# Attention with a bias on one Trainium2 core: the output of the last query tile is transposed and summed in quarters while rows still run

## The chip, the cores and the metric

One Trainium2 chip, one of its cores. The metric is the device time of one execution in microseconds; the median of several executions is compared. TensorE (PE) multiplies, VectorE (DVE), ScalarE (ACT) and GpSimd (POOL) work elementwise, SyncE (SP) issues most of the transfers. The engines run on their own and wait for each other by semaphores.

## The reference

Causal attention with layer norms at both ends and a residual. Two batches of 2,048 tokens of 512 features, 16 heads of 64 with one key and value head for all, a bias per head, and one extra key and value from `cond`.

```python
xn = layernorm(x, g_in)
q = (xn @ Wq).reshape(b, n, H, DH).transpose(0, 2, 1, 3) * scale
kv = xn @ Wkv
k, v = (kv[..., :DH], kv[..., DH:])        # one null key and value ahead of them
sim = jnp.einsum('bhid,bjd->bhij', q, k) + bias
sim = jnp.where(causal_mask, neg, sim)
sim = jnp.where(mask_p[:, None, None, :], sim, neg)
attn = jax.nn.softmax(sim, axis=-1)
out = jnp.einsum('bhij,bjd->bhid', attn, v)
out = out.transpose(0, 2, 1, 3).reshape(b, n, INNER) @ Wo
return x + layernorm(out, g_out)
```

## The kernel before, in words

The queries are cut into 16 tiles `t` of 128 (`QT`). A tile has 32 rows (`STEPS`): a row is one head and one batch, with keys up to 128 (t + 1). Row 0 to 31 of a tile are heads 0 to 15, both batches in turn. Eight rows (`BODY`) are four heads of both batches, one of the four quarters (`TURNS`) of a tile. A row is worked in steps of 512 keys; from tile 8 on its first 512 keys are turned by DMA transposes, as the last step of the row, the others by TensorE. In the last tiles a row has four steps.

What a row does: `scores` (L705) makes 512 columns at a time in one of two score banks `sp`; VectorE (`add_bias`, L1114) adds the bias and keeps the minimum; ACT (`exp`, L829) takes the exponential of the whole row, 2 us for 2,048 keys; POOL (`split`, L561) splits the 512 keys for the DMA transposes; TensorE transposes the rest (`turn_p`, L718) into one of three `tp` banks, ACT writes the high half `pth` (`p_high`), VectorE the low half `ptl` (`p_low`), and `times_v` (L729) multiplies both with the values into `op`. Every product of the kernel is made of float16 halves: high by high, high by low, low by high. ACT copies `op` to `att` after four rows (`take_o`, L853). For each quarter POOL then finishes four heads: `null_shifts`, ACT's `null_weights`, `denominators` and `normalise` (L536), which adds the null value and multiplies with the inverse sum.

Beside the rows run small units, one after the other through a bank of their own (`tp` bank 3 from tile 4 on): x, q, k and v of the next tile, and `att` (four transposes of 128 by 128) and `out` (24 matmuls of 256 columns, half a batch of `att @ Wo`) of the tile before. Each is evacuated by ACT (high half: `ath`, or `y`) and VectorE (low half: `atl`, or the moments `yhalf`), and the next unit starts when VectorE has freed the bank. `BESIDE` (L304) gives their order and L321 to L337 spread them over the steps of a tile by their `COST`. In the last tile only the 112 pieces of tile 14's `att` and `out` are left, from row 10 to row 30.

On each engine the order is the program's. ACT does at a step: `p_high` of three steps ahead, the exponentials that are due, `null_weights`, `take_o`, and then the small units that end at this step.

Each `y` tile is then normalised: `y_std` on POOL, `norm_y` on VectorE, `rows_out` on POOL (times `g_out`, plus the residual `xres`), and stored. In tile 15 `rows_out` of tile 14 and all of `att` and `out` of tile 15 stand behind the last row, as eight units in a line (`for kind, i in EPILOGUE`, L776), with the ending of the last rows in `last_rows` (L1066).

```python
for kind, i in EPILOGUE:
    other(QT - 1, kind, i, 0, COST[kind])
```

## Time and profile before

| | us |
|---|---|
| median of 3 executions | 2010.2 (2007.47 to 2012.87) |
| the profiled execution | 2013.89 |
| its span | 2012.2 |
| PE busy | 1767.5 (88%) |
| DVE busy | 1660.1 (83%) |
| ACT busy | 1408.9 (70%) |
| POOL busy | 890.3 (44%) |

The span runs from the first to the last recorded event of the execution; 1.7 us of its time lie around it. Busy shares are averages over tiles of different width. "L637" is a line of the kernel; `tp`, `ath` and so on are its tiles, the output ahead of the arrow and the inputs behind it. Where a time stands after a bracket and an arrow, it is idle time of the engine and what ended it. The chain of waits goes back from the last event to whatever released each step.

### The profile page before, as it was taken

How to read it: one execution, taken by the hardware profiler on the slowest of the kernel's cores; microseconds unless marked ns; L12 is line 12 of the kernel's file. 1: busy time of each engine (PE TensorE's matmuls, PEld its weight loads, DVE VectorE, ACT ScalarE, POOL GpSimd, SP SyncE). 2: the span in 40 equal slices, each digit the busy share in tenths (PEclk: the TensorE clock that was granted, in tenths of full speed). 3: DMA queues.
4: the chain of work that ended last, by engine and by line, in shares of the span. 5: the costliest groups of instructions: out<-in, count | busy, mean ns of one | idle time of the engine just before them, and what ended most of it. 6: DMA issues, size and time to landing. Idle time of an engine off the chain costs nothing.

```text
span 2012.2 us, 60418 instructions
## 1 busy us (share of the span) xinstructions
PE 1767.5 (88%) x22976; PEld 1389.3 (69%) x22976; DVE 1660.1 (83%) x4353; ACT 1408.9 (70%) x3085; POOL 890.3 (44%) x1264
## 2 busy tenths in 40 slices
PE   0679998889999988988998998899999999999995
PEld 0567786777777766666776776666766777776774
DVE  6788887888888977778888887888888888889893
ACT  1477786667777767677776776677777777777771
POOL 4044433222322226665665555454554444445443
PEclk9899999999999999999999999999999999999997
DMA  3123232222323227868778676666557556667741
GB/s 119 35 70 97 74 112 77 76 90 79 97 88 106 85 64 164 148 145 187 152 167 170 151 163 149 158 150 148 142 139 184 140 131 172 143 150 173 161 112 42
DMA packets 324736, 251.97 MB, mean 125 GB/s; under 512 B 276193, under 2 KB 282849, under 8 KB 321378
## 3 DMA queue, kind: packets, MB, share of 16 engines
q1 hardware_dynamic: 322448, 239.39, 48.2%
q10 hardware_dynamic: 2002, 8.73, 2.2%
q8 instruction: 184, 3.01, 0.6%
q14 instruction: 102, 0.84, 0.1%
HBM read 164.18 MB, written 8.39 MB: 86 GB/s over the span
## 4 chain that ended last, share of the span: by engine, by line
PE 57%; DVE 18%; issue 8%; ACT 8%; DMA 3%; POOL 0%; DVEq 0%; SPq 0%; POOLq 0%; ACTq 0%
PE tp L637 15%; PE tp L725 13%; PE sp L713 8%; PE sp L715 8%; DVE ps L1141 7%; PE op L749 4%; PE op L753 4%; PE op L751 4%; DVE ptl L928 4%; ACT ps L839 3%; DMA pt<-hl 2%; ACT pth L793 2%; DVE qa L928 2%; DVE atl L928 1%; ACT qa L793 1%
## 5 line engine op out<-in xcount | busy, mean ns | idle before, releaser
L793 ACT ACTIVATE pth<-tp 128x512 f16<-128x512 f32 (+3 forms) x1024 | 524.9, 515 | 354.7 <-PE tp L725 347.8
L928 DVE SCALAR_TENSOR_TENSOR ptl<-tp,pth 128x512 f16<-128x512 f32 (+3 forms) x1024 | 598.7, 585 | 5.5 <-ACT pth L793 5.2
L1141 DVE CUSTOM_DVE_ANT_0 ps<-sp,bs,rowmin 128x512 f32<-128x512 f32 (+3 forms) x768 | 495.7, 645 | 111.2 <-PE sp L715 85.4
L725 PE MATMUL tp<-ident,ps 128*128 128x128 f32 x3328 | 552.7, 280 | 23.1 <-DVE ptl L928 16.5
L713 PE MATMUL sp<-k,qa 128*128 128x512 f16 (+3 forms) x1280 | 451.3, 353 | 40.9 <-DVE rowmin L1141 33.6
L715 PE MATMUL sp<-k,qb 65*128 65x512 f16 (+3 forms) x1280 | 452.6, 354 | 0.0
L839 ACT ACTIVATE ps<-ps,lifted 128x1152 f32<-128x1152 f32 (+7 forms) x256 | 417.4, 1631 | 8.3
L749 PEld LDWEIGHTS op<-v,pth 128*128 128x128 f16 x3328 | 311.3, 99 | 153.7 <-DVE ptl L928 70.2
L725 PEld LDWEIGHTS tp<-ident,ps 128*128 128x128 f32 x3328 | 384.7, 143 | 44.2 <-DVE ptl L928 29.7
L749 PE MATMUL op<-v,pth 128*128 128x64 f16 x3328 | 405.2, 194 | 1.4 <-DVE ptl L928 1.3
L1141 DVE CUSTOM_DVE_ANT_0 ps<-sp,bs,nsn 128x512 f32<-128x512 f32 (+3 forms) x512 | 355.4, 694 | 61.9 <-issue 30.5
L753 PE MATMUL op<-v,ptl 128*128 128x64 f16 x3328 | 401.9, 194 | 0.0
L751 PE MATMUL op<-v,pth 128*128 128x64 f16 x3328 | 401.2, 193 | 0.0
L570 POOL CAST hl<-ps 128x512 f16<-128x512 f32 x256 | 156.7, 612 | 530.6 <-ACT ps L839 523.1
L751 PEld LDWEIGHTS op<-v,pth 128*128 128x128 f16 x3328 | 305.1, 99 | 85.4 <-issue 4.1
L571 POOL TENSOR_TENSOR hl<-ps,hl 128x512 f16<-128x512 f32 x256 | 297.4, 1162 | 21.1
L753 PEld LDWEIGHTS op<-v,ptl 128*128 128x128 f16 x3328 | 302.4, 98 | 0.0
L839 ACT ACTIVATE ps<-ps,rowmin 128x128 f32<-128x128 f32 (+7 forms) x256 | 197.7, 772 | 5.8 <-DVE rowmin L1141 5.8
L637 PE MATMUL tp<-xth,wqh 128*128 128x256 f16 x512 | 145.2, 284 | 56.3 <-DVE qa L928 22.3
L713 PEld LDWEIGHTS sp<-k,qa 128*128 128x128 f16 x1280 | 127.2, 99 | 72.6 <-DVE rowmin L1141 59.8
L637 PE MATMUL tp<-woh,ath 128*128 128x256 f16 x512 | 143.8, 281 | 32.7 <-DVE atl L928 31.3
L928 DVE SCALAR_TENSOR_TENSOR qa<-tp,qa 64x256 f16<-64x256 f32 x256 | 108.3, 423 | 61.7 <-ACT qa L793 58.1
(129 smaller groups left out, 3172.7 us busy)
## 6 DMA issues: line engine op xcount, KB each, us to landing
bs<-in_fside_16xSxS SPq DMA_DIRECT2D x16, 1024.0 KB, 6.1
bs<-in_fside_16xSxS SPq DMA_DIRECT2D x16, 960.0 KB, 5.2
bs<-in_fside_16xSxS SPq DMA_DIRECT2D x16, 896.0 KB, 4.8
bs<-in_fside_16xSxS SPq DMA_DIRECT2D x16, 832.0 KB, 5.1
bs<-in_fside_16xSxS SPq DMA_DIRECT2D x16, 768.0 KB, 4.6
bs<-in_fside_16xSxS SPq DMA_DIRECT2D x16, 704.0 KB, 4.8
bs<-in_fside_16xSxS SPq DMA_DIRECT2D x16, 640.0 KB, 4.5
bs<-in_fside_16xSxS SPq DMA_DIRECT2D x16, 576.0 KB, 4.7
```

The lines of the kernel that those rows point to most:

```text
L571: nc.gpsimd.tensor_tensor(low, p, high, ALU.subtract).then_inc(split_ready, 1)
L637: ins = nc.tensor.matmul(dst, a, m, start=i == 0, stop=i == len(pairs) - 1, skip_group_check=True)
L713: nc.tensor.matmul(dst, qa[:, t % 2, h, b, :], k1[:, b, a:e], start=True, stop=False, skip_group_check=True)
L715: nc.tensor.matmul(dst, qb[0:DH + 1, t % 2, h, b, :], k2[0:DH + 1, b, a:e], start=False, stop=True, skip_group_check=True).then_inc(scores ...
L725: ins = nc.tensor.transpose(tp[:, unit_slot(n), i * P:(i + 1) * P], ps[:, row % ROWS, kb * P:(kb + 1) * P], ident[:, :])
L749: nc.tensor.matmul(dst, ph[:, a], v[:, kb, b, 0, :], start=at == 0 and i == 0, stop=False, skip_group_check=True)
L751: nc.tensor.matmul(dst, ph[:, a], v[:, kb, b, 1, :], start=False, stop=False, skip_group_check=True)
L753: ins = nc.tensor.matmul(dst, pl[:, a], v[:, kb, b, 0, :], start=False, stop=last and kb == keys(step)[-1], skip_group_check=True)
L793: return nc.scalar.activation(dst, src, ACT.Copy, scale=scale)
L839: nc.scalar.activation(ps[:, row % ROWS, 0:(t + 1) * P], ps[:, row % ROWS, 0:(t + 1) * P], ACT.Exp, bias=most, scale=-1.0, accum_out=rsum[ ...
L928: return nc.vector.scalar_tensor_tensor(out=dst, in0=src, scalar=scale, in1=hi_half, op0=ALU.mult, op1=ALU.subtract)
L1141: nc.vector.tensor_tensor_reduce(ps[:, row % ROWS, a:e], sp[:, q % SP, 0:e - a], bias_row(t, h, a, e), -1.0, least, ALU.add, ALU.min, rowm ...
```

## The change

1. `att` units take the four heads of a quarter for both batches, in place of eight heads of one batch, and each waits for its own quarter alone. In `BESIDE` all four stand ahead of `out` 0.
2. In tile 15 the units of tile 14 stand in rows 9 to 23 in place of 10 to 30. `att` 0 and 1 of tile 15 stand in rows 25 and 26.
3. The last tile's output is summed over 512 columns at a time in two banks, batch 0 in `tp` bank 3 and batch 1 in a score bank (`last_out`), 48 matmuls of 512 columns in place of 96 of 256. For batch 1 the first 12 stand two steps apart among the last rows, the other 36 behind them, in an order by quarters.
4. `null_weights` of the last quarter stands on ACT directly behind the last exponential. The last quarter is normalised by VectorE in two halves (`last_heads`). `y_std`, `norm_y` and `rows_out` of tile 14 stand ahead of the end of the last tile.
5. `last_rows` reads the sums from PSUM: moments of 512 columns, one pass (y - mean) * g_out, one pass times the deviation plus residual. Each batch is stored on its own, and the residual is loaded ahead of tile 14's store.

```diff
@@ -120,3 +120,2 @@
-        rows_of = [y] * (QT - 1) + [xin]
...
@@ -222,2 +223,4 @@
+        NORMAL_STEPS = sum((2 if turned(t) else 3) * TURNS for t in range(QT)) - 1
+
         def bias_slots(t):
@@ -304,3 +307,3 @@
         BESIDE = [("x", 0), ("x", 1)] + [("q", i) for i in range(8)] + [
-            ("att", 0), ("k", 0), ("att", 1), ("v", 0), ("out", 0), ("att", 2), ("out", 1), ("att", 3), ("out", 2),
+            ("att", 0), ("k", 0), ("att", 1), ("v", 0), ("att", 2), ("att", 3), ("out", 0), ("out", 1), ("out", 2),
             ("out", 3)]
@@ -320,4 +323,4 @@
             theirs.sort(key=lambda e: BESIDE.index(e[1:]))
-            start_at = first_step[STEPS * t + (0 if t + 1 < QT else 10)]
-            end_at = first_step[STEPS * t + STEPS - 2]
+            start_at = first_step[STEPS * t + (0 if t + 1 < QT else 9)]
+            end_at = first_step[STEPS * t + (STEPS - 2 if t + 1 < QT else 23)]
             total, before = sum(COST[e[1]] for e in theirs), 0
@@ -348,6 +351,12 @@
         apart_unit = unit_of[APART_FROM]
-        for e in EPILOGUE:
-            apart.add((QT - 1, *e))
-            number[(QT - 1, *e)] = sides
+        for i in range(TURNS):
+            apart.add((QT - 1, "att", i))
+            number[QT - 1, "att", i] = sides
             sides += 1
+            if i < 2:
+                beside[first_step[ROWS_ALL - 7 + i]].append(((QT - 1, "att", i), 0, COST["att"]))
+        scored = max(step for step in pieces_at if pieces_at[step])
+        EARLY = {scored + 2 * k + 2: k for k in range(4)}
+        assert max(EARLY) < len(steps)
+        last_sp = (len(pieces) - 2) % SP
         assert all(number[e] < apart_unit for e in number if e not in apart)
@@ -360,2 +369,4 @@
+            if (t, kind, i) == (QT - 1, "att", TURNS - 1):
+                return 0
             return APART if (t, kind, i) in apart else unit_slot(number[t, kind, i])
@@ -404,3 +415,3 @@
             def store(t):
-                eng.dma_start(out[:, t * P:(t + 1) * P, :].rearrange("b p d -> p b d"), rows_of[t][:, :, :]
+                eng.dma_start(out[:, t * P:(t + 1) * P, :].rearrange("b p d -> p b d"), y[:, :, :]
                               ).then_inc(y_out, 16)
@@ -450,7 +461,8 @@
             eng.wait_ge(y_ready, B * (QT - 1))
-            store(QT - 2)
             load_residual(QT - 1)
-            eng.wait_ge(y_ready, B * QT)
-            store(QT - 1)
-            eng.wait_ge(y_out, 16 * QT)
+            store(QT - 2)
+            for b in range(B):
+                eng.wait_ge(y_ready, B * (QT - 1) + b + 1)
+                eng.dma_start(out[b, (QT - 1) * P:QT * P, :], xin[:, b, :]).then_inc(y_out, 16)
+            eng.wait_ge(y_out, 16 * (QT - 1 + B))
@@ -485,3 +497,6 @@
-                eng.wait_ge(is_free(t, "out", 2 * b + 1), number[t, "out", 2 * b + 1] + 1)
+                if t < QT - 1:
+                    eng.wait_ge(is_free(t, "out", 2 * b + 1), number[t, "out", 2 * b + 1] + 1)
+                else:
+                    eng.wait_ge(last_stats, b + 1)
                 inverse_std(yst if t < QT - 1 else yst[:, b:b + 1, :], sc[:, 8:9]).then_inc(ystd_ready, 1)
@@ -613,7 +628,9 @@
                         x_std(t + 2)
-                if t > 0:
+                    if t == QT - 1 and r == STEPS - 4:
+                        y_std(t - 1)
+                    if t == QT - 1 and r == STEPS - 2:
+                        rows_out(t - 1)
+                if 0 < t < QT - 1:
                     y_std(t - 1)
             denominators(QT - 1, TURNS - 1)
-            normalise(QT - 1, TURNS - 1)
-            rows_out(QT - 2)
             for b in range(B):
@@ -684,9 +701,8 @@
                 elif kind == "att":
-                    if i == 0 and lo == 0:
-
-                        eng.wait_ge(att_ready, TURNS * (t + 1))
-                    rows = att[:, t % 2, :, :, :].rearrange("p b h d -> p (b h d)")
+                    if lo == 0:
+                        eng.wait_ge(att_ready, TURNS * t + i + 1)
                     for c in range(lo, hi):
-                        at = (GROUP * i + c) * P
-                        ins = nc.tensor.transpose(dst[:, c * P:(c + 1) * P], rows[:, at:at + P], ident[:, :])
+                        rows = att[:, t % 2, c // 2, 4 * i + 2 * (c % 2):4 * i + 2 * (c % 2) + 2, :]
+                        ins = nc.tensor.transpose(dst[:, c * P:(c + 1) * P], rows.rearrange("p h d -> p (h d)"),
+                                                  ident[:, :])
                 else:
@@ -694,4 +710,4 @@
                     b, cols = i // 2, slice(i % 2 * D // 2, (i % 2 + 1) * D // 2)
-                    if lo == 0:
-                        eng.wait_ge(is_free(t, "att", 2 * b + 1), number[t, "att", 2 * b + 1] + 1)
+                    if i == 0 and lo == 0:
+                        eng.wait_ge(is_free(t, "att", TURNS - 1), number[t, "att", TURNS - 1] + 1)
                         if t == 0 and i == 0:
@@ -704,2 +720,10 @@
+            def last_out(b, lo, hi):
+
+                ins = products(sp[:, last_sp, :] if b else tp[:, APART, :],
+                               [(a[:, b, c, :], w[:, c, :])
+                                for c in range(CO) for a, w in ((ath, woh), (ath, wol), (atl, woh))], 3 * lo, 3 * hi)
+                if hi == CO:
+                    ins.then_inc(last_full, 1)
+
             def scores(q):
@@ -775,4 +799,16 @@
                     other(t, kind, i, lo, hi)
-            for kind, i in EPILOGUE:
-                other(QT - 1, kind, i, 0, COST[kind])
+                if step in EARLY:
+                    if EARLY[step] == 0:
+                        eng.wait_ge(biased, pieces[-2][3] + 1)
+                        eng.wait_ge(side_free, number[QT - 1, "att", 1] + 1)
+                    last_out(1, EARLY[step], EARLY[step] + 1)
+            other(QT - 1, "att", 2, 0, COST["att"])
+            eng.wait_ge(side_free, number[QT - 1, "att", 2] + 1)
+            last_out(0, 0, 6)
+            last_out(1, 4, 6)
+            eng.wait_ge(unit_free, units)
+            other(QT - 1, "att", 3, 0, COST["att"])
+            eng.wait_ge(side_free, number[QT - 1, "att", 3] + 1)
+            for b in range(B):
+                last_out(b, 6, CO)
@@ -802,3 +838,3 @@
                     eng.dma_start(qb[0:DH, t % 2, :, :, :], qa[0:DH, t % 2, :, :, :]).then_inc(qb_in, 16)
-                if kind == "out" and 0 < t < QT - 1:
+                if kind == "out" and t > 0:
@@ -817,6 +853,5 @@
                 elif kind == "att":
-                    c0 = GROUP * (i % 2)
-                    ins = high(ath[:, i // 2, c0:c0 + GROUP, :], src.rearrange("p (c q) -> p c q", c=GROUP))
+                    ins = high(ath[:, :, 2 * i:2 * i + 2, :], src.rearrange("p (b c q) -> p b c q", b=B, c=2))
                 else:
-                    ins = high(rows_of[t][:, i // 2, i % 2 * D // 2:(i % 2 + 1) * D // 2], src[:, 0:D // 2])
+                    ins = high(y[:, i // 2, i % 2 * D // 2:(i % 2 + 1) * D // 2], src[:, 0:D // 2])
                 ins.then_inc(is_high(t, kind, i), 1)
@@ -899,2 +934,4 @@
                     next_row += 1
+                    if next_row == ROWS_ALL:
+                        null_weights(QT - 1, TURNS - 1)
                 if step < 0:
@@ -902,3 +939,3 @@
                 row, at = steps[step]
-                if row % BODY == BODY - 1 and at == per_row(tile_of(row)) - 1:
+                if row % BODY == BODY - 1 and at == per_row(tile_of(row)) - 1 and row < ROWS_ALL - 1:
                     null_weights(*divmod(row // BODY, TURNS))
@@ -912,5 +949,5 @@
                         other(*e)
+            other(QT - 1, "att", 2)
             take_o(quads)
-            for kind, i in EPILOGUE:
-                other(QT - 1, kind, i)
+            other(QT - 1, "att", 3)
@@ -1065,11 +1102,29 @@
+            def last_heads(half):
+
+                heads = slice(H - 4 + 2 * half, H - 2 + 2 * half)
+                o, its = att[:, (QT - 1) % 2, :, heads, :], slice(2 * half, 2 * half + 2)
+                if half == 0:
+                    eng.wait_ge(normal_step, NORMAL_STEPS)
+                eng.wait_ge(o_out, ROWS_ALL // 4 - 1 + half)
+                link(nc.vector.tensor_tensor(o, o, nullv[:, :, its, :], ALU.add))
+                ins = nc.vector.tensor_tensor(o, o, den[:, :, its].unsqueeze(3).broadcast_to([P, B, 2, DH]), ALU.mult)
+                if half == 1:
+                    ins.then_inc(att_ready, 1)
+
             def last_rows(b):
-                rows = rows_of[QT - 1][:, b, :]
+                y32 = sp[:, last_sp, :] if b else tp[:, APART, :]
+                rows = xin[:, b, :]
+                eng.wait_ge(last_full, b + 1)
+                link(nc.vector.bn_stats(st[:, b, 0:6], y32))
+                link(nc.vector.bn_aggr(yst[:, b, :], st[:, b, 0:6]))
+                stand(eng, last_stats)
+                link(nc.vector.scalar_tensor_tensor(
+                    out=rows, in0=y32, scalar=yst[:, b, 0:1], in1=gout[:, :], op0=ALU.subtract, op1=ALU.mult))
                 eng.wait_ge(ystd_ready, QT + b)
-                link(norm_rows(rows, b, yst))
-                link(nc.vector.tensor_tensor(rows, rows, gout[:, :], ALU.mult))
                 if b == 0:
                     eng.wait_ge(xres_in, 16 * QT)
-                nc.vector.tensor_tensor(rows, rows, xres[:, b, :], ALU.add).then_inc(y_ready, 1)
+                nc.vector.scalar_tensor_tensor(out=rows, in0=rows, scalar=yst[:, b, 1:2], in1=xres[:, b, :],
+                                               op0=ALU.mult, op1=ALU.add).then_inc(y_ready, 1)
@@ -1097,5 +1152,4 @@
                 elif kind == "att":
-                    c0 = GROUP * (i % 2)
-                    ins = low(atl[:, i // 2, c0:c0 + GROUP, :], src.rearrange("p (c q) -> p c q", c=GROUP),
-                              ath[:, i // 2, c0:c0 + GROUP, :])
+                    ins = low(atl[:, :, 2 * i:2 * i + 2, :], src.rearrange("p (b c q) -> p b c q", b=B, c=2),
+                              ath[:, :, 2 * i:2 * i + 2, :])
                 else:
@@ -1180,2 +1234,4 @@
                         norm_y(t - 2)
+                    if row == ROWS_ALL - 3:
+                        norm_y(QT - 2)
                     if r == 16 and t + 2 < QT:
@@ -1196,8 +1252,10 @@
                         other(*e)
-            norm_y(QT - 2)
+            other(QT - 1, "att", 2)
             inverses(TURNS * QT)
-            for kind, i in EPILOGUE:
-                other(QT - 1, kind, i)
-                if kind == "out" and i % 2 == 1:
-                    last_rows(i // 2)
+            eng.wait_ge(inverse_ready, TURNS * QT)
+            for half in range(2):
+                last_heads(half)
+            other(QT - 1, "att", 3)
+            for b in range(B):
+                last_rows(b)
```

Three places show the order. The first is ACT at the last row of the program: `lifted` and `ps` are its exponential, `pn` the null weights, `pth` the high halves. Before:

```order
L836 ACTIVATE lifted<-rowmin,powers 128x1 [waits biased]
L839 ACTIVATE ps,rsum<-ps,lifted 128x2048 [waits lifts]
L793 ACTIVATE pth<-tp 128x512 [waits pv_done,unit_full] x2
L793 ACTIVATE y<-tp 128x256 [waits side_full,y_out]
L793 ACTIVATE pth<-tp 128x512 [waits pv_done,unit_full] x4
L827 ACTIVATE pn<-pn 128x2x4 [waits null_shift]
L793 ACTIVATE att<-op 128x128 [waits pv_done]
L793 ACTIVATE att<-op 128x128
L793 ACTIVATE ath<-tp 128x512 [waits side_full] x2
```

and with the change:

```order
L871 ACTIVATE lifted<-rowmin,powers 128x1 [waits biased]
L874 ACTIVATE ps,rsum<-ps,lifted 128x2048 [waits lifts]
L862 ACTIVATE pn<-pn 128x2x4 [waits null_shift]
L829 ACTIVATE pth<-tp 128x512 [waits pv_done,unit_full] x6
L829 ACTIVATE ath<-tp 128x2x256 [waits side_full]
L829 ACTIVATE att<-op 128x128 [waits pv_done]
L829 ACTIVATE att<-op 128x128
L829 ACTIVATE ath<-tp 128x2x256 [waits side_full]
```

`pn` has moved ahead of the six last copies, the copy of `y` out of them, and `ath` of a whole epilogue has become two.

The second is POOL from `pn`, the shift of the null weights behind the last row's split, on (`yst` is the deviation of tile 14's rows, `y` those rows). Before:

```order
L507 TENSOR_TENSOR pn<-lifted,nsn 128x2x4 [waits lifts]
L545 TENSOR_TENSOR att<-att,nullv 128x2x256 [waits normal_step,o_out]
L549 TENSOR_TENSOR att<-att,den 128x2x256 [waits normal_step,inverse_ready]
L477 TENSOR_SCALAR yst<-yst,sc 128x2 [waits side_free]
L478 TENSOR_TENSOR yst<-yst,powers 128x2 [waits pool_link]
L523 TENSOR_TENSOR den<-pn,rsum 128x8 [waits att_ready,null_p]
L532 TENSOR_TENSOR nullv<-pn,nv 128x512
L545 TENSOR_TENSOR att<-att,nullv 128x2x256 [waits normal_step,o_out]
L549 TENSOR_TENSOR att<-att,den 128x2x256 [waits normal_step,inverse_ready]
L556 TENSOR_TENSOR y<-y,gout 128x512 [waits yn_ready]
L559 TENSOR_TENSOR y<-y,xres 128x512 [waits xres_in,pool_link]
```

and with the change:

```order
L522 TENSOR_TENSOR pn<-lifted,nsn 128x2x4 [waits lifts]
L560 TENSOR_TENSOR att<-att,nullv 128x2x256 [waits normal_step,o_out]
L564 TENSOR_TENSOR att<-att,den 128x2x256 [waits normal_step,inverse_ready]
L571 TENSOR_TENSOR y<-y,gout 128x512 [waits yn_ready]
L574 TENSOR_TENSOR y<-y,xres 128x512 [waits xres_in,pool_link]
L571 TENSOR_TENSOR y<-y,gout 128x512
L574 TENSOR_TENSOR y<-y,xres 128x512 [waits pool_link]
L538 TENSOR_TENSOR den<-pn,rsum 128x8 [waits att_ready,null_p]
L547 TENSOR_TENSOR nullv<-pn,nv 128x512
```

The four operations on `y` stand ahead of `den` and `nullv`, the last `att` pair has left POOL, and the two `yst` rows now stand ahead of the last split.

The third is TensorE behind the last row, with the change:

```order
L706 MATMUL tp<-ident,att 128x128 [waits att_ready,side_free]
L706 MATMUL tp<-ident,att 128x128 x3
L654 MATMUL tp<-woh,ath 128x512 [waits side_free]
L654 MATMUL tp<-wol,ath 128x512
L654 MATMUL tp<-woh,atl 128x512
...
L654 MATMUL sp<-woh,ath 128x512
...
L706 MATMUL tp<-ident,att 128x128 [waits att_ready,side_free,unit_free]
L706 MATMUL tp<-ident,att 128x128 x3
L654 MATMUL tp<-woh,ath 128x512 [waits side_free]
...
L654 MATMUL sp<-woh,ath 128x512
```

In place of `att` units and 96 matmuls of 256 columns each behind a wait for the bank, two hand-overs are left.

## Rows read from the trace of the kernel before

**Rows 1.** The page, its first line: the span.

```profile
span 2012.2 us, 60418 instructions
```

**Rows 2.** Chain that ended last, 1880 us to the end: start us, us, what.

```profile
1897.13 0.22 PE sp L715
...
1968.03 0.70 DVE ptl L928
1969.69 0.46 ACT att L793 x2
1970.30 1.49 POOL att L545
...
1973.18 0.88 PE tp L691 x4
1974.08 0.61 ACT ath L793
1974.71 0.70 DVE atl L928
...
1978.07 5.29 PE tp L637 x24
...
1995.81 5.18 PE tp L637 x24
...
2001.92 2.81 PE tp L637 x24
...
2005.64 0.22 DVE yst L1106
...
2006.91 0.56 DVE xin L1053
...
2008.22 0.69 DVE xin L1074
```

**Rows 3.** Timeline of ACT, the exponentials of five rows of the last tile.

```profile
1855.37 2.00 ACT L839 ACTIVATE ps<-ps,lifted 128x2048 f32<-128x2048 f32 x1
...
1860.15 2.01 ACT L839 ACTIVATE ps<-ps,lifted 128x2048 f32<-128x2048 f32 x1
...
1892.62 2.00 ACT L839 ACTIVATE ps<-ps,lifted 128x2048 f32<-128x2048 f32 x1
...
1899.37 2.01 ACT L839 ACTIVATE ps<-ps,lifted 128x2048 f32<-128x2048 f32 x1
...
1904.48 2.01 ACT L839 ACTIVATE ps<-ps,lifted 128x2048 f32<-128x2048 f32 x1
```

**Rows 4.** Waits from 1856 to 1962 us: us in total, times, longest.

```profile
PE tp L637 <- DVE atl L928: 3.7, 3, 1.2
```

**Rows 5.** Timeline of ACT at the last row's exponential.

```profile
1960.89 2.00 ACT L839 ACTIVATE ps<-ps,lifted 128x2048 f32<-128x2048 f32 x1
...
1962.90 1.06 ACT L793 ACTIVATE pth<-tp 128x512 f16<-128x512 f32 x2
```

**Rows 6.** Timeline of POOL from there on.

```profile
1964.99 0.21 POOL L507 TENSOR_TENSOR pn<-lifted,nsn 128x8 f32<-128x8 f32 x1
...
1972.99 1.27 POOL L556 TENSOR_TENSOR y<-y,gout 128x512 f32<-128x512 f32 x1
...
1976.90 1.27 POOL L559 TENSOR_TENSOR y<-y,xres 128x512 f32<-128x512 f32 x1
```

**Rows 7.** Windows of 2 us of the tail: busy us, granted clock, DMA.

```profile
1974.00:1976.00 2.00, 0.59 (x4) 0.55 (x4) 0.69 (x1) 0.60 (x1) 1.92 (x3) 0.50 0.00 0
...
2002.00:2004.00 2.00, 2.00 (x19) 1.80 (x20) 0.00 (x0) 0.00 (x0) 0.00 (x0) 1.00 0.00 0
```

**Rows 8.** DMA issues of the program: KB each, us to landing.

```profile
out<-xin SPq DMA_DIRECT2D x1, 512.0 KB, 2.8
...
bs<-in_fside_16xSxS SPq DMA_DIRECT2D x16, 256.0 KB, 3.1
```

**Rows 9.** Line 1043, moments of 512 columns: ns min/median/max.

```profile
L1043 DVE BATCH_NORM_STATS2 st<-xin x8: 660/672/690, 1083.4 to 1556.4; 128x6 f32<-128x512 f32 x8
```

More of the change, by code:

```diff
@@ L186, in cond_attention @@
         y_ready = sem("y_ready")
+        last_full = sem("last_full")
+        last_stats = sem("last_stats")
         def stand(eng, passed):
```

2 lines of the change are left out of this document (1 added, 1 removed).

## Prediction

> **What bounds the kernel now.** I began with the page: one profiled execution of 2013.9 us, span 2012.2 us [rows 1], 3.7 us above the median of the runs (2010.2 us). I work out differences against that execution and take them off the median. The chain of waits then shows two regimes. Through the rows the chain is a matmul, a copy, a matmul, with TensorE all but full. After the last product with the values, which frees ACT's copy at 1969.69 us, everything is a single file of hand-overs to the end of the span [rows 2]: 1.49 us and one more operation on POOL, transposes, `ath`, `atl`, then four groups of 24 matmuls of 256 columns, each followed by its copies, and the normalisation of the last row block. That file is 2012.2 - 1969.7 = 42.5 us, and nothing else runs beside it. The change is aimed there, so this is where I read most.
>
> The second thing to read is the pace of the last tile. The exponentials on ACT mark the rows: 4.78 us apart where no side work stands (1855.37 to 1860.15), 5.11 us with it (1899.37 to 1904.48), and 6.75 us where an `att` unit is handed on (1892.62 to 1899.37) [rows 3]. Three such rows occur, and three waits of TensorE for `atl` lie in them [rows 4].
>
> **The tail, part by part.** From the last product on, the new order is: transposes of `att` 2, 24 matmuls of 512 columns, transposes of `att` 3, 6 matmuls for batch 0, 6 for batch 1, two row endings, two stores.
>
> - A hand-over transposes, `ath`, `atl` takes 1975.45 - 1973.18 = 2.27 us [rows 2], measured at the half clock; the four transposes take 0.88 us of it and would take 0.44 at the full one. So 1.83 us. It comes twice: 3.7 us. `att` 2 is ready before it is wanted, since POOL's second product on it ends before the two last products with the values.
> - A matmul of 512 columns costs 0.22 us at full clock [rows 2] (the score at 1897.13). 24 of them: 5.3 us. Then 6 for batch 0: 1.3 us. The other 6 lie beside batch 0's ending.
> - An ending: moments of 512 columns 0.67 us [rows 9], aggregation 0.22, from there to the first use of the deviation 2006.91 - 2005.86 = 1.05 us of POOL, which now covers the first of the two passes, then the second pass 0.69 [rows 2]. With the links 2.75 us, twice, since VectorE does them one after the other: 5.5 us. How a pass that reads PSUM compares is not in the trace; `ptl`, which reads PSUM too, took 0.70 for 512 columns, so I take the same. It is covered by POOL's 1.05 anyway.
> - The last store. 512 KB landed in 2.8 us, and 256 KB in a busy stretch in 3.1 [rows 8]; from VectorE's last end at 2008.91 to the end of the span it is 3.3 us. I take 3.1 for half the bytes, with bounds of 2.4 and 3.3. The Trainium skill ("DMA: Bandwidth & Descriptors", the cost model with its fixed part) says that about 2 us of a transfer are independent of its size; by that the half-size store would save 0.4 us and not 1.4. The trace has nothing so small to the output, so this stays its word.
>
> Sum 3.7 + 5.3 + 1.3 + 5.5 + 3.1 = 18.9 us in place of 42.5: **23.6 us less**.
>
> What had been in the file and must now be hidden: `att` 3 is finished by VectorE (two halves, four operations of 256 columns, some 0.45 us each by the 0.69 of 512). It needs `nullv` from POOL. POOL now does the four `y` operations of tile 14 before it (1972.99 to 1978.17, 5.2 us [rows 6]). They start once POOL has finished `att` 2, two operations like the pair from 1970.30 to 1973.04 [rows 2], 2.7 us after the `pn` at 1964.99, at about 1967.7; so `nullv` comes at 1967.7 + 5.2 + 1.5 = 1974.4, `att` 3 at 1976.3. TensorE wants it after the 24 matmuls, at about 1978. It is late by nothing, with under 2 us in hand.
>
> **What the rows pay for it.** Nothing is free in TensorE's stretch.
>
> - The side work of tile 14 (112 pieces: 96 matmuls of 0.11 us and 16 transposes) moves from 20 rows into 14. 5.6 pieces a row cost 0.6 us, which over a TensorE load of 4.5 gives the 5.11; 8 a row give 5.37. But its `att` units now stand at steps 0 and 2 of a row, where by the order ACT does not meet an exponential between the transposes and `ath`; before, three of them ended on the step with the exponential. Three waits of 1.5 to 1.6 us go. From the exponential of row 11 to that of row 31 it was 1960.89 - 1855.37 = 105.5 us. Now: two rows with two `att` units each, limited by VectorE, 5.7 each; twelve of 5.37; five at 4.78 and a last of 4.1; 0.9 for `att` 0 and 1 of tile 15. Together 104.7: **0.8 us less**.
> - The 12 early matmuls into the score bank (2.6 us) stand where TensorE will wait for ACT after the last exponential. Nothing.
> - A **new wait**: ACT now asks for the null weights straight behind the last exponential. POOL gives `pn` only at 1964.99 + 0.21 [rows 6], since its split of that row comes first, while ACT was free at 1962.90 and used it for two `pth` copies [rows 5]. The six `pth` copies behind it start 2.5 us later, and they are the drain of the pipeline, each feeding VectorE's `ptl` and TensorE. One copy of `y` and its moments (0.65 us) no longer stand among them. **1.85 us more** at the last product.
> - Tiles 1 to 14: `att` 2 and 3 now stand together ahead of `out` 0. The number of short units is the same and only their step within a row changes. From what the exponential costs when met, 1.6 us, one more or one fewer such meeting in half the tiles is up to 10 us either way at the extreme; counting the steps by the order I find about as many as before. Zero, with 3 us to each side.
> - SP loads the last residual before it stores tile 14. Both were issued near 1978 and are now some 5 us earlier. Nothing.
>
> **Sum:** -23.6 - 0.8 + 1.85 = -22.6 us. 2010.2 - 22.6 = **1987.6 us** (1991.3 for an execution like the profiled one).
>
> **The rivals.**
>
> *A, the half clock.* In the tail the granted clock stood at 0.50 after TensorE had been idle for 3.5 us (from 1969.7 to 1973.2), and the group of 24 at 1978.07 took 5.29 us; the group at 2001.92, after a pause of 0.93 us behind the one at 1995.81, ran at 1.00 in 2.81 [rows 2, 7]. In the changed tail the pauses are 1.4 us each, nearer to the latter, but the new ACT wait puts one of nearly 2 us shortly before. At half the clock (1.2 in place of 2.4 GHz) the 24 matmuls cost 5.3 more, two transposings 0.9, batch 0's six 1.3: +7.5 us, 1995.1 us. If only part of the 24 is slow, 1990. The Trainium skill ("TensorE: Matmul & The Clock Gate", What's actually happening) holds the slow clock to be the default, which only activity lifts; by it a fall in the drain would last into the 24 matmuls, and A would be the outcome. The fall after the 3.5 us agrees; no row shows it for a pause of 1.4 us.
>
> *B, the drain is longer.* POOL's `nullv` comes late, or the waits for `biased` and for `side_free` ahead of the early matmuls hold up the `pth` chain. Each us that `att` 3 is later than 1978 is a us of the end. With 3 to 5 us of it, 1991 to 1993 us.
>
> *C, slower than before.* Place: the `att` and `out` units of tiles 1 to 14. Price: 1.6 us for each hand-over that now meets an exponential [rows 3]. It decides once the 14 tiles lose over 1.6 us each, that is one such meeting more in every tile; with two more in each it is 14 x 3.2 = 45 us, 2032 us. Against it: the counts of such steps that the order shows are about the same, and in tile 15 there are fewer.
>
> *D, no gain.* The change doesn't bring the matmuls forward because `att` 0 and 1 of tile 15 are not ready in row 25. Against it: they were finished in rows 13 and 21. It would end within 6 us of before.
>
> **How the numbers follow.** Forecast 0.56, A whole or in part 0.27, B 0.10, D 0.04, C 0.03. The forecast's own bounds: 3 us of the middle tiles either way, the store, the noise of a median; 1982.5 to 1992. Adding A and B at the upper end gives 1982.5 to 1996. A measurement of this kernel tells about 0.3%, 6 us, from no change. Faster by more than that is the forecast, A and B: 0.93; within it D: 0.04; slower C: 0.03.
>
> **What would show it.** In the profile after: the stretch from the last `ptl` to the end of the span 18 to 20 us (26 with A); 24 matmuls into tp and sp in 5.3 us; ACT idle some 2.3 us behind the last exponential, released by POOL `pn`; `att` 3's transposes released by TensorE itself and not by VectorE; no wait for `atl` in the last tile's rows; rows of about 5.4 us from row 11 to row 23. The forecast is wrong if the last exponential starts later by over 3 us, or if a group of the tail waits on POOL.

## The result, and the profile after

The changed kernel took **1996.96 us** (median of 6 runs, 1992.57 to 2002.96) beside 2010.97 us for the kernel before (median of 6). The ratio is 0.9931, 95% interval 0.9911 to 0.9952: faster, by 14 us or 0.7%. The forecast was 1987.6 us, with a range of 1982.5 to 1996.0, so the time lies 9 us above the forecast and 1 us outside the range. The profiled execution took 1996.1 us, its first line of the page against [rows 1] being:

```profile
span 1994.4 us, 60319 instructions
```

17.8 us less of span, where the working had 22.6. (A pair of profiled executions overstates the gain here: 14 us by the medians, 17.8 by this pair, since this execution of before lay above its median. More on that at the end of the account.) The first question is whether the end of the kernel did what it should. The chain that ended last, from 1964 us on (start us, us, what):

```profile
1964.90 2.10 ACT ps L874 x2
...
1969.36 0.59 ACT pth L829
...
1975.64 0.48 PE tp L706 x4
1976.15 0.61 ACT ath L829
1976.78 0.70 DVE atl L965
1977.52 4.06 PE tp L654 x18
1981.58 1.29 PE sp L654 x6
1982.88 0.45 PE tp L706 x4
1983.35 0.61 ACT ath L829
1983.98 0.70 DVE atl L965
1984.73 1.48 PE tp L654 x6
1986.23 0.71 DVE st L1120
...
1991.17 0.75 DVE xin L1128
```

It does. The row at 1975.64 is the transposing of `att` 2, right behind the last product. Where the old chain had four groups of 24 matmuls behind each other [rows 2] now stand 24 matmuls of 512 columns (the 18 and the 6, 5.35 us), a hand-over, six matmuls and the ending. From 1975.64 to the end of the span it is 18.7 us, in place of 42.5. The second transposing (1982.88) starts as the matmuls before it end: nobody waits for `att` 3.

The clock, by windows of 2 us (us, length, busy us of PE, PEld, DVE, ACT, POOL, granted clock, DMA share, GB/s), which in the old tail stood at 0.50 at 1974 us [rows 7]:

```profile
1970.00:1972.00 2.00, 1.28 (x29) 1.28 (x30) 1.85 (x3) 1.17 (x3) 1.80 (x3) 1.00 0.68 131
...
1976.00:1978.00 2.00, 0.59 (x4) 0.24 (x4) 0.80 (x2) 0.93 (x3) 2.00 (x3) 1.00 0.07 16
1978.00:1980.00 2.00, 2.00 (x11) 0.93 (x10) 1.61 (x4) 0.00 (x0) 0.00 (x0) 1.00 0.81 204
...
1982.00:1984.00 2.00, 1.31 (x9) 0.69 (x6) 0.02 (x1) 0.60 (x1) 0.00 (x0) 1.00 0.00 0
```

It stays at 1.00, the level of 2.4 GHz, through both pauses of TensorE.

The new wait of ACT is there too. Its timeline at the last row, and POOL's, which answer to [rows 5] and [rows 6] (start us, us, engine, line, operation, in brackets the idle time before it and the releaser):

```profile
1964.90 2.01 ACT L874 ACTIVATE ps<-ps,lifted 128x2048 f32<-128x2048 f32 x1
...
1969.24 0.21 ACT L862 ACTIVATE pn<-pn 128x8 f32<-128x8 f32 x1 [2.24 <-POOL pn L522]
1969.36 1.55 ACT L829 ACTIVATE pth<-tp 128x512 f16<-128x512 f32 x3
```

```profile
1969.00 0.20 POOL L522 TENSOR_TENSOR pn<-lifted,nsn 128x8 f32<-128x8 f32 x1
...
1976.96 1.04 POOL L547 TENSOR_TENSOR nullv<-pn,nv 128x512 f32<-128x512 f32 x1
```

ACT is idle for 2.24 us (2.3 was forecast), and from the last exponential to the transposing behind the last product it is now 10.74 us; from the last exponential to ACT's copy behind the last product it was 8.80 (1960.89 to 1969.69). So 1.94 us of price, where the sum had 1.85.

The waits of TensorE in the last tile's rows, 1810 to 1965 us, answer to [rows 4] (us in total, times, longest):

```profile
PE tp L654 <- DVE atl L965: 0.2, 1, 0.2
```

What was argued for the end thus came out, but for one of the signs that the prediction had named for being wrong: the last exponential was not to start over 3 us later, and it starts 4.0 us later (1964.90 for 1960.89). From the first exponential of tile 15 to the end of the span, before took 212.3 us and the change takes 189.8: 22.5 us less. But the span is only 17.8 us less, and tile 15 begins 4.8 us *later* (1804.57 in place of 1799.81), so the missing time is in tiles 1 to 14, which the sum had at nothing. The tiles can be told apart on ACT: the exponential of a row widens by 128 columns as a new tile begins. Two of these rows of before, where tile 1 and tile 4 begin:

```profile
125.77 0.50 ACT L839 ACTIVATE ps<-ps,rowmin 128x256 f32<-128x256 f32 x1
...
305.26 0.82 ACT L839 ACTIVATE ps<-ps,rowmin 128x640 f32<-128x640 f32 x1
```

and the same two of the change:

```profile
126.21 0.50 ACT L874 ACTIVATE ps<-ps,rowmin 128x256 f32<-128x256 f32 x1
...
321.31 0.82 ACT L874 ACTIVATE ps<-ps,rowmin 128x640 f32<-128x640 f32 x1
```

Tiles 1 to 3 take 195.1 us in place of 179.5. By tiles, in us, from such rows, with a second profiled execution of each kernel (runs r1 and r2 below):

| stretch | before | before, again | after | after, again |
|---|---|---|---|---|
| start of tile 1 | 125.8 | 126.5 | 126.2 | 125.8 |
| tile 1 | 49.5 | 50.2 | 53.6 | 53.4 |
| tile 2 | 60.1 | 61.7 | 65.8 | 65.7 |
| tile 3 | 69.9 | 72.7 | 75.7 | 75.7 |
| tiles 4 to 7 | 435.8 | 434.5 | 435.4 | 435.3 |
| tiles 8 to 11 | 549.9 | 551.4 | 536.5 | 540.1 |
| tiles 12 to 14 | 508.9 | 508.9 | 511.4 | 512.3 |
| tile 15 and the tail | 212.3 | 210.0 | 189.8 | 189.8 |

So, in the first pair, two errors of opposite sign, each over four times the 3 us that I had allowed: **+15.6 us in tiles 1 to 3**, **-13.4 us in tiles 8 to 11**. That they partly cancel is luck.

**Where the narrow tiles lose.** TensorE's waits over tile 2, 175 to 235 us of before and 180 to 246 of the change (us in total, times, longest):

```profile
PE tp L637 <- DVE atl L928: 1.0, 1, 1.0
```

```profile
PE tp L654 <- DVE atl L965: 3.6, 1, 3.6
```

and what stands at that wait, on TensorE's timeline of the change:

```profile
223.00 0.64 PE L706 MATMUL tp<-ident,att 128*128 128x128 f32 x4
227.22 0.27 PE L654 MATMUL tp<-woh,ath 128*128 128x256 f16 x1 [3.58 <-DVE atl L965]
```

followed by the clock, in windows of 2 us:

```profile
226.00:228.00 2.00, 0.78 (x7) 0.74 (x8) 1.07 (x3) 0.00 (x0) 0.43 (x1) 0.97 0.25 83
228.00:230.00 2.00, 2.00 (x12) 1.38 (x11) 0.00 (x0) 0.00 (x0) 0.00 (x0) 0.50 0.13 48
230.00:232.00 2.00, 2.00 (x14) 1.54 (x13) 0.00 (x0) 0.24 (x1) 0.00 (x0) 0.68 0.00 0
```

`att` 3 is transposed at 223.00, and `out` 0 stands next on TensorE. In the old layout `out` 0 read only the first half of the transposed output, `att` 0 and 1. With the heads by quarters each batch needs all four, so `out` 0 needs `att` 3, its direct neighbour. In these tiles a whole unit is issued at one step, and the units go through all four `tp` banks in turn, so that a unit waits for its direct neighbour only where it reads what that one made. TensorE stops for the full hand-over, 3.6 us here since VectorE has rows' work, moments of x and the `atl` of `att` 2 ahead of it, and then runs at the half clock through the next window and into the one after. In tiles 1 and 3 the change has the same wait, 3.5 and 3.6 us, where before had 0.9 and 0.7. So about 2.7 us a tile are the wait itself. The mean granted clock over each of the three tiles is 0.94 to 0.95, where the first execution of before had 1.00, and that is an explanation for the rest of the 5.2 us a tile.

**Where the wide tiles win.** Row 23 to row 24 of tile 11, before and after, on ACT's timeline:

```profile
1246.60 1.58 ACT L839 ACTIVATE ps<-ps,lifted 128x1536 f32<-128x1536 f32 x1
1254.80 1.58 ACT L839 ACTIVATE ps<-ps,lifted 128x1536 f32<-128x1536 f32 x1
```

```profile
1253.04 1.58 ACT L874 ACTIVATE ps<-ps,lifted 128x1536 f32<-128x1536 f32 x1
1256.95 1.58 ACT L874 ACTIVATE ps<-ps,lifted 128x1536 f32<-128x1536 f32 x1
```

8.20 us in one, 3.91 in the other. The chain of waits of before shows why:

```profile
1246.60 0.47 ACT ps L839
...
1248.60 0.50 ACT ath L793
1249.12 0.70 DVE atl L928
...
1249.87 0.82 PE tp L637 x3
1250.70 0.85 PE tp L725 x4
```

TensorE's timeline has the wait at the first matmul of `out` 1:

```profile
1249.87 0.40 PE L637 MATMUL tp<-woh,ath 128*128 128x256 f16 x1 [2.08 <-DVE atl L928]
```

The four transposes of `att` 2 ended on the step on which ACT turned to the exponential, `ath` came 2 us later, and `out` 1 stood one step behind. `out` 1 reads nothing of `att` 2 in the old layout: it is the second half of batch 0 and reads `att` 0 and 1. It waits for the bank. From tile 4 on all small units share `tp` bank 3, so that each waits until VectorE has emptied it of the unit ahead, whatever it reads. That is also why the new dependency is nothing new for tiles 4 to 7: there `out` 0 waits for its neighbour in any layout, and these tiles take 435.4 us for 435.8.

The four transposes at 1250.70 take 0.85 us, the half clock, where they take 0.44 at the full one. In the new order `att` 2 does not end on that step, and this row has no wait. A part of it is given back in rows 20 to 22: from the exponential of row 20 to that of row 28 the four tiles are together 9.4 us shorter, and 9.5 in the second execution of the change (7.9 against the second execution of before). The other 4 us of the 13.4 lie in rows 0 to 19 and are not shown to be the order's: the second execution of the change has 0.3 there in place of 4.0, and the second of before is 3.1 longer there than the first. What differs between two executions in these rows is looked at in the last section.

### The profile page after: what moved, and what is told of

It is laid out like the page before. It is cut to its first block, busy times and chain, and to the rows that moved or that the text cites. A ratio compares the mean times of both kernels' runs of the same rounds, so it can differ in the third digit from the quotient of the medians.

```text
span 1994.4 us, 60319 instructions
## 1 busy us (share of the span) xinstructions
PE 1767.9 (89%) x22928; PEld 1380.9 (69%) x22928; DVE 1659.8 (83%) x4353; ACT 1406.8 (71%) x3081; POOL 887.1 (44%) x1262
## 4 chain that ended last, share of the span: by engine, by line
PE 55%; DVE 19%; issue 9%; ACT 8%; DMA 3%; DVEq 0%; POOL 0%; SPq 0%; POOLq 0%; ACTq 0%
PE tp L654 14%; PE tp L749 13%; PE sp L737 8%; DVE ps L1195 8%; PE sp L739 7%; PE op L773 4%; DVE ptl L965 4%; PE op L777 4%; PE op L775 4%; ACT ps L874 3%; DMA pt<-hl 2%; DVE qa L965 2%; ACT pth L829 2%; ACT qa L829 1%; DVE atl L965 1%
## 5 line engine op out<-in xcount | busy, mean ns | idle before, releaser
L654 PE MATMUL tp<-xth,wqh 128*128 128x256 f16 x512 | 146.4, 286 | 54.3 <-DVE qa L965 21.3
L654 PE MATMUL tp<-woh,ath 128*128 128x256 f16 (+1 forms) x488 | 136.6, 280 | 22.8 <-DVE atl L965 18.3
```

The lines of the kernel that those rows point to most:

```text
L654: ins = nc.tensor.matmul(dst, a, m, start=i == 0, stop=i == len(pairs) - 1, skip_group_check=True)
```

## The experiments

Eight variants ran, and both kernels once more. None leaves out or changes part of the computation. They ran in three groups on different chips, each beside the kernel before, whose median there was 2015.09 us (e1 to e4), 2013.64 (e5 to e8) and 2010.71 (r1 and r2); across groups the ratios are to be compared and not the times. "The tail" is the stretch from the first operation behind the last product to the end of the span; times of tiles are of each one's profiled execution.

**e1_order_only**: the kernel before with the new order of units alone.

```diff
-  ("att", 0), ("k", 0), ("att", 1), ("v", 0), ("out", 0), ("att", 2), ("out", 1), ("att", 3), ("out", 2),
+  ("att", 0), ("k", 0), ("att", 1), ("v", 0), ("att", 2), ("att", 3), ("out", 0), ("out", 1), ("out", 2),
```

> The kernel before with one line changed: att 2 and att 3 stand together ahead of out 0 in the list of small units. Theory 1 (the new order of the units costs tiles 1 to 3, where a unit is issued whole at one step and out 0 now waits for att 3 of the step before): tiles 1 to 3 take 54, 66 and 76 us in place of 49, 60 and 70 (+15 us together), tiles 8 to 11 lose some us of theirs, the whole comes out 3 to 12 us slower than before. Theory 2 (the narrow tiles are slower for another part of the change, the heads by quarters, and the order is neutral): tiles 1 to 3 as before, the whole within 3 us of before.

Measured: 1998.36 us, ratio 0.9919 (0.9902 to 0.9936), five rounds. Tiles 1, 2 and 3 took 50.1, 60.3 and 70.3 us, as in before. The theory that the order slows them fell, and so did the other, that the whole would stay within 3 us of before. Tiles 8 to 11 took 536.3 us, 13.6 less, as with the whole change, and from row 23 to row 24 of tile 11 it was 3.92 us. And the tail took 37.0 us in place of 42.5, which I had not expected: with the four `att` units and then the four `out` units in a row, only the first group of 24 is slow in this trace's chain, three run at the full clock:

```profile
1968.16 4.57 PE tp L637 x24
...
1973.65 2.81 PE tp L637 x24
...
1977.63 2.81 PE tp L637 x24
...
1981.37 2.81 PE tp L637 x24
```

What follows: the order alone is a gain of 16 us, and what slows tiles 1 to 3 needs the new layout of the heads as well. One line of the change thus gives as much as all of it (0.9919 beside 0.9931). By the traces the rest of the change takes another 18.3 us off the tail (37.0 to 18.7), and pays for it with 14.4 us in tiles 1 to 3, 2.7 in tiles 4 to 7 and 3.8 in the last tile ahead of the tail.

**e2_v_between** and **e3_v_between_narrow**: the changed kernel, with `v` 0 of the next tile between `att` 3 and `out` 0, in all tiles (e2), or only in those in which a unit is issued whole (e3).

```diff
+  NARROW = BESIDE[:12] + [("att", 1), ("att", 2), ("att", 3), ("v", 0)] + BESIDE[16:]
-  theirs.sort(key=lambda e: BESIDE.index(e[1:]))
+  theirs.sort(key=lambda e: (NARROW if t < APART_FROM else BESIDE).index(e[1:]))
```

> The changed kernel with v 0 put between att 3 and out 0 in all tiles. Theory 1: the hand-over att 3 to out 0 is covered by v 0, tiles 1 to 3 take 49 to 51, 60 to 62 and 70 to 72 us, the whole is 12 to 15 us faster than the changed kernel, near 1983. Theory 2: tiles 1 to 3 stay at 54, 66 and 76 us, no change.

> The same only in tiles 0 to 3, the order of the changed kernel from tile 4 on. Theory 1: as with all tiles, 12 to 15 us faster than the changed kernel, and the difference to the kernel with it in all tiles tells what the order is worth in the wide tiles: I expect under 3 us. Theory 2: no change.

Measured: e2 1988.26 us, ratio 0.9868 (0.9848 to 0.9887); e3 **1981.03 us**, ratio 0.983 (0.981 to 0.985). Tiles 1 to 3 took 180.9 us in e2 and 178.7 in e3 (195.1 in the change, 179.5 before); the wait for `atl` is gone from e3's tile 2. e2 is slower than e3 by 7 us, where under 3 were expected, and its tiles 11 to 14 by 7.8 together: there the three `att` units stand on other steps again, and which of them costs the 7 us was not tried. In the narrow tiles what was lost comes back once something stands between `att` 3 and its reader.

**e5_needless_wait**: the dependency alone. e1, in which `out` 0 also waits until `att` 3 is evacuated, though it does not read it.

```diff
+                    if i == 0 and lo == 0:
+                        eng.wait_ge(is_free(t, "att", TURNS - 1), number[t, "att", TURNS - 1] + 1)
```

> The kernel before with the new order of the units (as in the run with the order alone) and one wait more: out 0 also waits for att 3, which it doesn't need in the old layout. Theory (tiles 1 to 3 lose by the hand-over att 3 to out 0, which the old layout doesn't need and the layout by quarters does): tiles 1 to 3 take 54, 66 and 76 us as in the changed kernel, in place of 50, 60 and 70. Rival (it is the transposes or copies by quarters): they stay at 50, 60 and 70.

Measured: 2010.49 us in one run, 3 below the before of its group, where e1 lay 17 below. Tiles 1 to 3: 54.0, 64.2 and 76.9 us, 14.3 us more than e1 and as slow as the change. Tile 2 has the wait of the change:

```profile
PE tp L637 <- DVE atl L930: 3.5, 1, 3.5
```

With e1 and e3 this settles it from both sides: order without dependency, nothing; order with dependency, +14 us; dependency with something in between, nothing.

**e6_gap_after_att2**: the kernel before, in which `out` 1 starts two steps later in tiles 8 to 11; a test of the explanation for the wide tiles. The bank has more time to become free; `att` 2 stays on the exponential's step.

```diff
+                if 8 <= t < 12 and e[1:] == ("out", 1):
+                    at += 2
```

> The kernel before with out 1 started two steps later in tiles 8 to 11, nothing else. Theory (a small unit that ends on the step with ACT's exponential, with the next unit one step behind, costs over 2.5 us, and this is what the new order took away): the stretch between the exponentials of rows 23 and 24 falls from 6.9 to 8.2 us to under 4.5, with at most 1.5 us given back in other rows, so 8 to 12 us less over the four tiles. Rival (the gain of tiles 8 to 11 came from the clock alone, by luck of the run): the stretch stays or the loss appears elsewhere, the tiles within 2 us of before.

Measured: 2002.22 us, ratio 0.9947 (0.9929 to 0.9966). Tiles 8 to 11 took 536.8 us: 13.1 less than before's 549.9, about as much as the whole change gives there, of which 8.7 us lie between the exponentials of rows 20 and 28. Row 23 to 24 of tile 11:

```profile
1235.24 1.58 ACT L841 ACTIVATE ps<-ps,lifted 128x1536 f32<-128x1536 f32 x1
1239.48 1.58 ACT L841 ACTIVATE ps<-ps,lifted 128x1536 f32<-128x1536 f32 x1
```

4.24 us in place of 8.20. Two steps of distance are enough for this wait.

**e4_null_late**: the changed kernel, with ACT's null weights of the last quarter back at the end of the last row: the price of the new wait by itself.

```diff
-                    if next_row == ROWS_ALL:
-                        null_weights(QT - 1, TURNS - 1)
-                if row % BODY == BODY - 1 and at == per_row(tile_of(row)) - 1 and row < ROWS_ALL - 1:
+                if row % BODY == BODY - 1 and at == per_row(tile_of(row)) - 1:
```

> The changed kernel with the null weights of the last quarter back at the end of the last row on ACT. If the wait behind the last exponential costs what the prediction says: ACT starts its six copies straight behind the exponential, and from the start of the last exponential to the last product it is 8.1 to 8.7 us in place of 10.6, about 2 us less in the whole, too little to tell by the times. Rival (the drain is limited by the copies themselves): 10.6 us stays.

Measured: 1994.64 us, ratio 0.9905 (0.9886 to 0.9925). The copies stand straight behind the exponential again:

```profile
1964.17 2.01 ACT L874 ACTIVATE ps<-ps,lifted 128x2048 f32<-128x2048 f32 x1
...
1966.17 1.06 ACT L829 ACTIVATE pth<-tp 128x512 f16<-128x512 f32 x2
```

From the last exponential to the last product's successor it is 8.97 us (10.74 in the change; 8.1 to 8.7 were expected), and the tail stays at 18.7. So the wait costs 1.8 us, and moving the null weights forward won nothing: `att` 3 was ready in time without it.

**e7_no_early**: the changed kernel, with the 12 early matmuls behind the last row.

```diff
-                if step in EARLY:
-                    if EARLY[step] == 0:
-                        eng.wait_ge(biased, pieces[-2][3] + 1)
-                        eng.wait_ge(side_free, number[QT - 1, "att", 1] + 1)
-                    last_out(1, EARLY[step], EARLY[step] + 1)
-            last_out(1, 4, 6)
+            eng.wait_ge(biased, pieces[-2][3] + 1)
+            last_out(1, 0, 6)
```

> The changed kernel without the 12 early matmuls of batch 1: all 18 stand behind the last row. Theory (they are free where they stand): the stretch from the last product to the end is 2.6 us longer, 21.3 us, and from the exponential of row 11 to that of row 31, and from there to the last product, nothing changes (106.0 and 10.7). Rival (they cost where they stand, TensorE being the bound there): the rows get 1 to 2.6 us faster and it comes out even.

Measured: one run of 1999.85 us. The tail took 21.3 us, 2.6 more, as expected. But the stretch from the last exponential to the last product's successor took 12.9 us in place of 10.7, which I had not expected. The windows of that stretch:

```profile
1966.00:1968.00 2.00, 0.18 (x7) 0.06 (x3) 0.00 (x0) 0.00 (x0) 1.76 (x3) 1.00 0.13 27
1968.00:1970.00 2.00, 0.32 (x7) 0.33 (x8) 1.07 (x2) 1.67 (x4) 1.80 (x4) 0.67 0.40 80
1970.00:1972.00 2.00, 2.00 (x27) 1.94 (x25) 0.81 (x2) 0.56 (x1) 1.92 (x3) 0.50 0.28 51
```

and TensorE at the end of its wait for the first `ptl` behind the last exponential, in e7 and in the change:

```profile
1969.68 0.23 PE L773 MATMUL op<-v,pth 128*128 128x64 f16 x1 [3.50 <-DVE ptl L961]
```

```profile
1970.72 0.20 PE L773 MATMUL op<-v,pth 128*128 128x64 f16 x1 [1.59 <-DVE ptl L965]
```

Without the early matmuls TensorE stands idle for 3.50 us, and its clock falls. In the change, whose rows stand 1.0 us later, six of them lie between the last exponential's start and that wait; it is 1.59 us, and the clock stays at 1.00. Against that, rows 11 to 31 took 105.35 us, 0.6 less than with them. In all the early matmuls are worth 2.6 + 2.2 - 0.6 = 4.2 us, by one execution of e7; that the clock would fall in every one is not shown.

**e8_best**: e3 and e4 together.

> The changed kernel with v 0 between att 3 and out 0 in tiles 0 to 3, and with the null weights of the last quarter at the end of the last row. 1.8 us less than the former alone, by the drain (9.0 in place of 10.7 us), so near 1979, 1.6 to 1.9% less than the kernel before.

Measured: **1979.34 us** (1975.74 to 1983.38) against 2013.64, ratio 0.9829 (0.9812 to 0.9845), the fastest that was run. The 1.8 us of e4 are there in its trace (8.97 us, and 188.0 for tile 15 and the tail in place of 189.8), but e3 and e8 themselves can't be told apart by their times.

**r1_before_again** and **r2_after_again**: both kernels once more, for what of a trace is the kernel's and what is one execution's.

> The kernel before once more, for a second trace. If the 4.3 us between rows 23 and 24 of tiles 8 to 11 are a property of the order, they stand here too, within the 1.7 us that a clock at half for one stretch makes; if they were luck, they are gone.

> The changed kernel once more, timed beside the kernel before on one chip: a ratio of 0.991 to 0.995, and tiles 1 to 3 at 54, 66 and 76 us, tiles 8 to 11 with no stretch over 5.5 us between rows 23 and 24, the tail behind the last product at 18.7 us if the clock stays up and up to 26 us if it falls.

Measured: 2017.75 us in one run, and 1998.85 us with a ratio of 0.9937 (0.9917 to 0.9957), which repeats the result. The table above has both. The tail of r2 is 18.7 us again. Tiles 1 to 3 of the change repeat to 0.2 us (195.1 and 194.9); those of before are 179.5 and 184.7, so their loss is 10 to 16 us. In the other executions without the dependency, or with a unit in between, they took 178.7 to 181.1 us (e1, e2, e3, e6, e8), and in all five with it (both of the change, e4, e5, e7) 194.9 to 195.4. Row 23 to 24 of tiles 8, 9 and 11 of before repeats as 6.8, 6.0 and 7.8 us (6.9, 6.0 and 8.2), that of tile 10 comes out as 6.3 (7.9); in the change all four are 3.0 to 3.9 both times. A single tile may differ by 3 us between two executions of one kernel (tile 8 of the change: 121.1 and 124.3), and the sum over tiles 8 to 11 by as much (536.5 and 540.1), so their gain is 10 to 15 us.

## Why the prediction was wrong, point by point

**What bounds the kernel, and the tail: right.** 18.9 us were forecast for the file of hand-overs, 18.7 measured. Its terms: the hand-overs 1.88 and 1.85 us (1975.64 to 1977.52, 1982.88 to 1984.73) for 1.83 each; the 24 matmuls 5.35 for 5.3; six more 1.48 for 1.3. The two endings, from 1986.23 to 1991.92, 5.7 us for 5.5: the moments took 0.69 to 0.70 us for 0.67, the second pass, from SBUF, 0.75 for 0.69; the pass that reads PSUM took 0.75 and lay under POOL's work, as assumed. From VectorE's last end to the end of the span 2.4 us for 3.1, the largest miss among these terms. The two halves landed in 2.0 us (median of the two), by the view of DMA issues, where the 512 KB took 2.8 [rows 8]. The Trainium skill ("DMA: Bandwidth & Descriptors", Anatomy of one DMA — SWDGE (gpsimd) path) puts some 2.0 us of a transfer that GpSimd issues down as independent of its size. Taken over to this store, which SyncE issues, that gives an estimate of 0.4 us saved by half the size (half of 2.8 - 2.0); 0.8 was measured, so here less of the time is independent of the size.

Experiment e1 adds something to this term that the working had not seen. Of the 42.5 us of the old tail, 6.5 were the half clock in three of its four groups (5.29, 4.47 and 5.18 for 2.81). Another order of the same units removes most of it. And 42.5 us is the longest of three executions of the old tail; it took 41.3 in r1 and 40.8 in e6. The change's 23.8 us are thus partly the clock's.

**Rows 11 to 31: off by 1.3 us, and the wrong way.** 104.7 us forecast, 106.0 measured (1858.93 to 1964.90), against 105.5 before. Rows 11 to 25 took 75.9 us for my 75.8. The last six took 30.0 for 28.9; 0.6 of it are the early matmuls, which I had at nothing and which e7 takes away. The waits for `atl` went as forecast (3.7 to 0.2), yet the rows did not get shorter.

**The new wait of ACT: right.** 1.85 us forecast, 1.94 from the traces and 1.8 from e4.

**Tiles 1 to 14: this step failed.** The prediction said "The number of short units is the same and only their step within a row changes" and "Zero, with 3 us to each side". The first sentence overlooks what the diff says: the change doesn't only move units, it changes what they read. I counted meetings with the exponential and never wrote down, for each `out`, which `att` it now waits for and what stands between the two. Had I done so, tiles 1 to 3 would have shown `att` 3 and `out` 0 as neighbours with nothing between, for a price of a hand-over (1.83 us or, with VectorE's queue ahead of it, 3.6) and what the clock does after it; 5.2 us a tile were measured, 3.4 by the second pair. A second list, of the unit that each one waits for because of the shared bank, would have shown `att` 2 on the exponential's step and `out` 1 one step behind in tiles 8 to 11 of before, and given the gain. That is the second half of the error: my count took every meeting at 1.6 us whether or not someone waits for its result on the next step. 1.6 us was the price in tile 15; in tile 11 it is 4.3 us (8.20 - 3.91), the clock's part included, though about a third of it comes back in rows 20 to 22.

With what was measured in its place the sum goes out: tile 0 and before it +0.4, tiles 1 to 3 +15.6, tiles 4 to 7 -0.4, tiles 8 to 11 -13.4, tiles 12 to 14 +2.6, tile 15 and its tail -22.5, together -17.8 us (with the rounding of the rows). What makes the 2.6 of tiles 12 to 14 stays open: only the two executions of before took 508.9 us there, all others 511 or more, and among them e6 (511.2), whose program in these tiles is that of before.

**The rivals.** *A, the half clock*, did not happen: 1.00 in every window of the tail up to 1992 us, after pauses of 1.4 us and after ACT's wait. e7 shows how near it was. There the clock fell in the drain, which took 2.2 us more, in a kernel without the early matmuls. The Trainium skill ("TensorE: Matmul & The Clock Gate", What's actually happening) has the slow clock as the default, lifted by activity; e7's windows agree with that (1.00 at 1966, 0.50 at 1970 after the wait of 3.50 us), and the change's do too, since its pauses have work between them. But the prediction concluded from it that a fall in the drain lasts into the 24 matmuls, and in e7 it did not: 18 matmuls took 4.06 us, as in the change, after TensorE had worked on the last products from 1970 to 1976 us. *B, a long drain*: `nullv` came at 1978.0 (1976.96 and 1.04), 3.6 us later than worked out, because POOL's `pn`, `att` 2 and `y` all move with the last exponential, which is 4.0 us later than in before. `att` 3 was finished at 1979.8, still 3 us ahead of its transposing. *C, slower*: it named the right place, the `att` and `out` units of tiles 1 to 14, but not the mechanism of tiles 1 to 3: there it is no meeting with an exponential but a unit that reads what its neighbour has just made. It struck three tiles of the fourteen, with 5.2 us each and not 1.6, and tiles 8 to 11 went the other way. As a net +4.8 us it is a shift of the likeliest case and not a case of its own, which is how the range missed it. *D, no gain*: no.

The forecast's total was off by 4.8 us of span, and the median by some 9 us of time, the rest being that the profiled execution of before lay 3.7 us above its median and that of after 0.9 us below. The second pair is the same: 17.9 us of span, where its group's medians differ by 11.9, with r1 7 us above its group's median. Differences worked out on an execution that lies above its median, and then taken off the median, come out too large. The range was missed by 1 us only, less than the spread of one kernel's runs; the step that failed is the zero for tiles 1 to 14, whatever the total.

## What to carry to other kernels

When a change alters what a unit reads, write for each reader the last unit it now waits for, for its data and for its bank, and the number of steps between them, tile by tile, before and after: equal counts of units and of meetings did not show it here. Price such a wait with what comes behind it, since here a wait of 3.6 us made a tile 5 us longer and one of 2.1 us a row 4.3 us longer (8.20 for 3.91), once the clock had fallen. And where a change has two parts that can be run apart (here the order and the layout), the order alone gave 16 us, and one unit put between two others took what the layout cost off the whole change again (195.1 to 178.7 us in tiles 1 to 3).

## What the runs showed of the hardware that was not expected

- Work put into a pause was worth more than its own time. With six matmuls of 512 columns between the last exponential's start and the first `ptl` TensorE was idle for 1.59 us and the granted clock stayed at 1.00; without them it was idle for 3.50 us, the clock fell to 0.50, and four transposes took 0.91 us in place of 0.47 (one execution, e7).
- The same eight units, in another order, kept the full clock in three groups of four (2.81 us each, e1 and e5), where the old order had it in one of four in three executions (before, r1, e6).
- Of the 511 distances from row to row, nine in ten agree between two executions within 0.02 us, and the two of before differ by over 0.3 us in 29. Over the runs of the kernel before whose clock is on record the time goes with the mean granted clock, from 2006.37 us at 0.978 to 2020.42 at 0.968. Both fit the reading that two executions differ in which pauses let the clock fall; no run tests it. A stretch should be seen in a second execution before it is put down to the kernel.
